# Moving the side work of an attention stage: output bias, input rows, combination and scatters

**Profiler page.** One profiled execution on the slowest core, in us unless ns is written; L12 is line 12 of the kernel. 1 busy time (PEld: TensorE's weight loads), 2 busy tenths in 40 slices (PEclk: granted clock), 3 DMA queues, 4 the chain that ended last, 5 costly groups with the idle time before them and its releaser, 6 DMA issues.

```text
span 1218.8 us, 32407 instructions
## 1 busy us (share of the span) xinstructions
PE 911.5 (75%) x12594; PEld 743.6 (61%) x12594; DVE 930.8 (76%) x2040; ACT 728.5 (60%) x1093; POOL 798.9 (66%) x737
## 2 busy tenths in 40 slices
PE   3301999888997797798798895987887787699940
PEld 2301998776765575576676674765665565588930
DVE  7887677886777689688689788867788866677744
ACT  2111776646775685685686784766565565567724
POOL 2087725726875786886786764688776587377755
PEclk9999999989998899998898998999889888899975
DMA  9432434319993000000000000000000000133333
GB/s 342 140 109 72 136 96 115 99 52 190 189 196 52 5 9 6 8 9 6 8 8 4 2 2 1 11 15 19 10 15 11 1 20 27 45 85 102 98 126 126
DMA packets 91778, 78.26 MB, mean 64 GB/s; under 512 B 7952, under 2 KB 81040, under 8 KB 91376
## 3 DMA queue, kind: packets, MB, share of 16 engines
q1 hardware_dynamic: 82272, 58.18, 20.1%
q0 software_dynamic: 8640, 17.78, 4.7%
q10 hardware_dynamic: 720, 0.23, 0.1%
HBM read 30.07 MB, written 46.09 MB: 62 GB/s over the span
## 4 chain that ended last, share of the span: by engine, by line
POOL 35%; PE 25%; DVE 20%; issue 13%; ACT 3%; DMA 2%; DVEq 0%; POOLq 0%; SPq 0%; ACTq 0%
POOL arena_a L1867 9%; POOL arena_a L1849 7%; POOL arena_c L1871 3%; POOL xs L835 3%; POOL xs L803 3%; POOL xhl L864 3%; DVE arena_b L1769 2%; PE bank L1447 2%; PE bank L1449 2%; PE bank L1448 2%; POOL arena_c L1870 2%; DVE arena_a L1727 1%; PE bank L963 1%; PE bank L1523 1%; PE bank L965 1%
## 5 line engine op out<-in xcount | busy, mean ns | idle before, releaser
L1849 POOL TENSOR_TENSOR arena_a<-arena_b,trig_rows 128x512 f32<-128x512 f32 x128 | 160.4, 1273 | 5.3 <-issue 5.3
L1867 POOL TENSOR_TENSOR arena_a<-arena_a 128x1024 f16<-128x1024 f32 x64 | 137.8, 2153 | 38.1 <-ACT arena_a L1635 37.1
L1635 ACT ACTIVATE arena_c<-arena_a 128x1024 f16<-128x1024 f32 x64 | 67.6, 1057 | 133.2 <-DVE arena_a L1727 133.2
L1752 DVE TENSOR_TENSOR arena_b<-bank,decay 128x512 f32<-128x512 f32 x128 | 82.4, 685 | 54.6 <-PE bank L1523 54.2
L1727 DVE SCALAR_TENSOR_TENSOR arena_a<-bank,trig_cols 128x512 f32<-128x512 f32 x128 | 82.3, 684 | 34.2 <-PE bank L1449 33.3
L1769 DVE TENSOR_TENSOR arena_b<-arena_b 128x1024 f16<-128x1024 f32 x64 | 103.8, 1622 | 4.9 <-ACT arena_b L1635 4.9
L1028 ACT ACTIVATE bank<-bank,s_pre 128x1024 f32<-128x1024 f32 x46 | 50.0, 1088 | 94.4 <-PE bank L965 94.2
L1635 ACT ACTIVATE arena_b<-arena_b 128x512 f16<-128x512 f32 x128 | 77.3, 627 | 47.9 <-DVE arena_b L1752 47.9
L1362 POOL DMA_INDIRECT ys<-arena_b,row_at x78 | 75.2, 965 | 37.5 <-issue 20.7
L835 POOL DMA_INDIRECT xs<-xhl,slot_idx x64 | 72.8, 1137 | 40.4 <-issue 40.4
L1870 POOL TENSOR_TENSOR arena_c<-arena_c 128x130 f16<-128x130 f32 x64 | 34.8, 543 | 93.9 <-ACT arena_c L1685 93.9
(11 more groups left out here) (326 smaller groups left out, 4251.5 us busy)
## 6 DMA issues: line engine op xcount, KB each, us to landing
xs<-blank SPq DMA_DIRECT2D x8, 2210.0 KB, 32.9
xs<-arena_c SPq DMA_DIRECT2D x2, 3072.0 KB, 18.1
arena_b<-xs SPq DMA_DIRECT2D x46, 128.0 KB
ys<-arena_b SPq DMA_DIRECT2D x46, 128.0 KB
arena_b<-xs SPq DMA_DIRECT2D x39, 130.0 KB
arena_a<-in_w_up SPq DMA_DIRECT2D x1, 2048.0 KB, 13.1
arena_b<-in_w_down SPq DMA_DIRECT2D x1, 2048.0 KB, 13.6
arena_a<-ys SPq DMA_DIRECT2D x4, 512.0 KB, 5.0
```

The source lines that it names most:

```text
L1635: nc.scalar.activation(dst, src, ACT.Copy, scale=scale).then_inc(done, 1)
L1752: i = nc.vector.tensor_tensor(probs[:, h * BLK:(h + 1) * BLK].rearrange("p (c i) -> p c i", c=TPB), ps_so[:, h, :].rearrange("p (c i) -> p ...
L1849: i = nc.gpsimd.tensor_tensor(q_trig[h], q_relu[h], trig_rows[:, bass.ds(u * BLK, BLK)], ALU.mult)
L1867: nc.gpsimd.tensor_tensor(q_lo, arena_a[:, 0:2 * BLK], q_hi, ALU.subtract).then_inc(a["q_lo_done"], 1)
```

**Old kernel.**

| what | value |
|---|---|
| time of the profiled execution | 1220.65 us |
| its span | 1218.8 us |
| attention, first to last addition of a finished block (starts at 379.4 and 1036.1 us; 7 blocks) | 656.7 us, 93.8 us a block, 11.7 us a step |
| busy over the span | TensorE 911.5, VectorE 930.8, ScalarE 728.5, GpSimd 798.9 us |
| the page's chain that ended last | GpSimd 35%, TensorE 25%, VectorE 20%, issue 13% |
| probs_lo, the subtraction of line 1769, all 64 | 103.8 us, mean 1622 ns |
| block 842 to 936 us (94 us) | VectorE 76.96, GpSimd 70.69, TensorE 74.77, ScalarE 56.77 us busy |
| second mixture and tail, 1100 us to the end (118.8 us) | GpSimd 79.29, VectorE 70.02, ScalarE 64.73 us busy |

**Reference program.**

```python
x = x + 0.5 * ffn(layernorm(x))        # 8 experts, the best 2 per token, result normalized, plus the layer's input
x = x + attn(layernorm(x))             # linear attention, 16 heads of 64, cosine and sine features, causal sums
x = x + 0.5 * ffn(layernorm(x))

def ffn(x):                            # x is the normalized row
    w = softmax(x @ gate_w.T + expert_bias); keep and renormalize the two largest
    out = sum_e w[e] * (gelu(x @ w_up[e].T) @ w_down[e].T)
    return layernorm(out) + x          # "+ x" is the input row that the change treats

def attn(x):                           # relu(q), relu(k), times cos and sin of the position
    num_t = qc_t @ cumsum(kc v)_t + qs_t @ cumsum(ks v)_t;  den_t alike
    return (num / max(den, 1e-6)) @ Wo + bo   # "+ bo" is the output bias
```

**Change tried.** add_bias adds the output bias to a block's rows in step 5 of that block itself, before the attention's result is added, in place of step 0 of the next block, behind it. add_input (x + normalized x, on GpSimd) is gone for the second mixture: each block's scale and shift are kept, and ScalarE rescales the 32 tiles of x_tok by 1 + scale late, one tile in each of the last 32 passes of the second mixture. The combination, all in step 0 of a block before, is split over steps 2, 3 and 4; the pieces that follow it move back by two or three steps each. Scatters of rows for the second mixture, all at the end of a step before, are split: one between q_lo and s_lo, one or two at the end.

```diff
@@ ln_power, ln_line, ln_apply
+            if r:
+                return in_rstdh[:, n * TPB:(n + 1) * TPB], in_shift[:, n * TPB:(n + 1) * TPB]
+            return rstdh[:], ln_shift[:]
...
-                act.wait_ge(f["x_sum"], 2 + n_was + 1)
@@ scatter_next (parts of one descriptor set each, was: tiles of two)
+        SCATTER = {}
+        for group, steps, more in ((0, [(5, hp) for hp in range(2, 8)] + [(6, hp) for hp in range(8)],
+                                    ((5, 3), (5, 6), (6, 2), (6, 6))),
+                                   (1, [(7, hp) for hp in range(2, 8)], ((7, 3), (7, 4), (7, 6), (7, 7)))):
+            part = 0
+            for step in steps:
+                behind = 2 if step in more else 1
+                SCATTER[step] = group, range(part, part + 1), range(part + 1, part + 1 + behind)
+                part += 1 + behind
...
-        def add_input(g, n):
-
-            g.wait_ge(ln_norm, turn(1, n) + 1)
-            x = x_tok[:, n * TPB:(n + 1) * TPB, :]
-            nc.gpsimd.tensor_tensor(x, x, xn_new[:], ALU.add).then_inc(f["x_sum"], 1)
@@ second_act
+            def input_line(t):
+                nc.scalar.activation(x_tok[:, t, :], x_tok[:, t, :], ACT.Identity, bias=in_shift[:, t:t + 1],
+                                     scale=in_gain[:, t:t + 1]).then_inc(in_done, 1)
+
+            ln_line(act, 1, NBLK - 1)
...
+                if p >= SECOND - NTILE:
+                    input_line(p - (SECOND - NTILE))
@@ second_dve
-            v.wait_ge(a["att_x"], NBLK)
+            v.wait_ge(a["att_sum"], NBLK + 1)
             ln_stats(v, 1, NBLK - 1)
             copy_in(1)
-            ln_apply(v, 1, NBLK - 1)
...
+                if p == 6:
+                    v.wait_ge(ln_rstd, len(LN_ORDER))
+                    nc.vector.tensor_scalar(in_gain[:], in_rstdh[:], 1.0, None, ALU.add).then_inc(gain_done, 1)
@@ attention_pe (the transposes of blocks 4 to 7)
-                if hp == 7:
-                    if 0 < n <= EARLY:
-                        ln_transpose(pe, 0, EARLY + n - 1)
+                if hp == 1 and 1 < n <= EARLY + 1:
+                    ln_transpose(pe, 0, EARLY + n - 2)
@@ attention_act
                         if hp == 2:
                             if n > 0:
                                 ln_line(act, 1, n - 1)
+                        if hp == 5:
                             if 0 < n <= EARLY:
                                 finish_line(act, EARLY + n - 1)
-                        if hp == 5:
-                            if 0 < n <= EARLY:
-                                ln_line(act, 0, EARLY + n - 1)
...
-                        if hp == 7:
-                            if 0 < n <= EARLY:
-                                ln_copy(act, 0, EARLY + n - 1)
+                        if hp == 0 and 1 < n <= EARLY + 1:
+                            ln_line(act, 0, EARLY + n - 2)
+                        if hp == 1 and 1 < n <= EARLY + 1:
+                            ln_copy(act, 0, EARLY + n - 2)
@@ attention_dve
-                        v.wait_ge(a["att_x"], n)
+                        v.wait_ge(a["att_sum"], n + 1)
                         ln_stats(v, 1, n - 1)
                 if 0 < n <= EARLY:
                     late = EARLY + n - 1
-                    if hp == 0:
-                        combine(v, late)
-                    if hp == 4:
+                    if 2 <= hp < 5:
+                        combine(v, late, (hp - 2,))
+                    if hp == 6:
                         finish_apply(v, late)
+                    if hp == 7:
                         v.wait_ge(f["fin_x"], late + 1)
                         ln_stats(v, 0, late)
-                if 1 < n <= EARLY + 1 and hp == 0:
+                if 1 < n <= EARLY + 1 and hp == 3:
                     ln_low(v, EARLY + n - 2)
@@ add_attention
+            v.wait_ge(a["att_x"], n + 1)
@@ attention_pool
-                wait_apart(g, a["att_sum"], p + 2)
+                g.wait_ge(ln_norm, turn(0, p) + 1)
...
+                        group, ahead, behind = SCATTER.get((n, hp), (0, (), ()))
+                        scatter_next(g, group, ahead)
                         g.wait_ge(a["s_hi_done"], s + 1)
...
-                        if hp == 0:
-                            if n > 0:
-                                add_bias(n - 1)
+                        if hp == 5:
+                            add_bias(n)
                         if hp == 1:
                             if n > 0:
                                 ln_power(g, 1, n - 1)
-                        if hp == 3:
-                            if n > 0:
-                                add_input(g, n - 1)
...
-                        if 0 < n <= EARLY and hp == 1:
+                        if 0 < n <= EARLY and hp == 4:
                             finish_power(g, EARLY + n - 1)
-                        if 0 < n <= EARLY and hp == 4:
+                        if 0 < n <= EARLY and hp == 7:
                             ln_power(g, 0, EARLY + n - 1)
+                        scatter_next(g, group, behind)
```

More of the change, by code:

```diff
@@ L206, in build @@
         ln_shift, fin_shift = sb("ln_shift", [P, TPB]), sb("fin_shift", [P, TPB])
+        in_rstdh, in_shift, in_gain = (sb(f"in_{n}", [P, NTILE]) for n in ("rstdh", "shift", "gain"))
         fmv = sb("fmv", [P, TPB, 2])
@@ L332, in build @@
         passed = sem("passed")
-        twin_done = sem("twin_done")
+        twin_done, gain_done, in_done = sem("twin_done"), sem("gain_done"), sem("in_done")
         blank_step, blank_in = sem("blank_step"), sem("blank_in")
@@ L465, in ln_stats, with columns @@
             i.then_inc(ln_mean, 1)
+        def columns(r, n):
+            if r:
+                return in_rstdh[:, n * TPB:(n + 1) * TPB], in_shift[:, n * TPB:(n + 1) * TPB]
+            return rstdh[:], ln_shift[:]
         def ln_power(g, r, n):
+            scale, shift = columns(r, n)
             g.wait_ge(ln_mean, turn(r, n) + 1)
@@ L472, in ln_power @@
             g.wait_ge(ln_step, 2 * turn(r, n) + 1)
-            nc.gpsimd.tensor_tensor(rstdh[:], var4[:], minus_half[:, 0:TPB], ALU.pow)
-            nc.gpsimd.tensor_scalar(ln_shift[:], mv[:, :, 0], -1.0, None, ALU.mult).then_inc(ln_step, 1)
+            nc.gpsimd.tensor_tensor(scale, var4[:], minus_half[:, 0:TPB], ALU.pow)
+            nc.gpsimd.tensor_scalar(shift, mv[:, :, 0], -1.0, None, ALU.mult).then_inc(ln_step, 1)
             g.wait_ge(ln_step, 2 * turn(r, n) + 2)
-            nc.gpsimd.tensor_tensor(ln_shift[:], ln_shift[:], rstdh[:], ALU.mult).then_inc(ln_rstd, 1)
+            nc.gpsimd.tensor_tensor(shift, shift, scale, ALU.mult).then_inc(ln_rstd, 1)
         def ln_line(act, r, n):
@@ L483, in ln_line @@
             if r_was:
-                act.wait_ge(f["x_sum"], 2 + n_was + 1)
                 act.wait_ge(xhl_lo, 2 + n_was + 1)
+            scale, shift = columns(r, n)
             for t in range(TPB):
-                i = nc.scalar.activation(xn_new[:, t, :], tile_of(x_tok, n, t), ACT.Identity, bias=ln_shift[:, t:t + 1],
-                                         scale=rstdh[:, t:t + 1])
+                i = nc.scalar.activation(xn_new[:, t, :], tile_of(x_tok, n, t), ACT.Identity, bias=shift[:, t:t + 1],
+                                         scale=scale[:, t:t + 1])
             i.then_inc(ln_norm, 1)
@@ L494, in ln_apply @@
             v.wait_ge(ln_hi, turn(r, n) + 1)
-            if turn(r, n) and LN_ORDER[turn(r, n) - 1][0]:
-                v.wait_ge(f["x_sum"], 2 + LN_ORDER[turn(r, n) - 1][1] + 1)
             for t in range(TPB):
@@ L792, in route_next, with scatter_next @@
             assert step[0] == SLOT_STEPS[g + 1], (g, step[0])
-        def scatter_next(g, group, tiles):
+        def scatter_next(g, group, parts):
             at, _, first = GROUPS[group]
-            if tiles[0] == 0:
+            if parts and parts[0] == 0:
                 g.wait_ge(twin_done, (4, 6, 8)[group])
@@ L800, in scatter_next @@
                 g.wait_ge(blank_in, 16 * 8)
[L801 to L805, removed]
+            for part in parts:
+                t, choice = divmod(part, 2)
+                nc.gpsimd.indirect_dma_start(
+                    d["xs2"], bass.IndirectOffsetOnAxis(slot_idx2[:, choice, at + t:at + t + 1], axis=0),
+                    source(first + t, 1, F32)[:, 0, choice, :], None).then_inc(scat2[group], 16)
+        SCATTER = {}
[7 more added lines that the diff above has]
+                part += 1 + behind
+            assert part == 2 * GROUPS[group][1]
         def stored(g, slot):
@@ L885, in finish_line, with combine, combine_first @@
             i.then_inc(f["fin_z"], 1)
-        def combine(v, q):
+        def combine(v, q, parts=range(3)):
             tile0 = (q % 8) * TPB
+            if 0 in parts:
+                combine_first(v, q, tile0)
+            if 1 in parts:
+                combine_second(v, q, tile0)
+            if 2 in parts:
+                combine_stats(v, q)
+        def combine_first(v, q, tile0):
```

(14 more changed lines are left out.)

**Effect.** Run time went down by 2.7%.

The changed kernel takes 1184.96 us (median of four runs, 1181.16 to 1189.64); the kernel before took 1218.4 us beside it. The ratio is 0.9731, 95% interval 0.9667 to 0.9795. In a second timing of the changed kernel the ratio was 0.9727 (0.9700 to 0.9753). The profiled span went from 1218.8 to 1187.8 us.

A forecast was written before the change was run, and what follows sets the result against it. The prediction took attention, 93.8 us a block, to be bound by a chain of steps over four engines, none full. Its terms, 16 + 7 + 9 - 2 = 30 us less, gave 1186 us, range 1166 to 1208.

The forecast's parts named there:

- the largest term: Blocks 1 to 4, step 0: splitting the combination into pieces was to return some 4 us a block, 16 us.
- The combination holds VectorE in the chain of step 0; cut up, it gives 16 us.: Blocks 1 to 4: the combination holds VectorE from 462.18 to 468.25 us; in pieces, some 4 of 6 us return each.
- in steps where VectorE has gaps: Attention, blocks 1 to 4: combination pieces of at most 2.8 us fit VectorE's gaps, returning some 4 us of 6.
- Less waiting and less work on GpSimd (the bias, the input rows, the statistics out of step 1), 7 us.: GpSimd in attention: less bias waiting, no input rows, finish_power out of step 1; 1 us a block, 7 us.
- 54.6 us of waiting: GpSimd's wait before the bias, ahead of the next q_lo; most of it was said to overlap late VectorE work.
- A scatter between q_lo and s_lo, less GpSimd work and earlier release avoid a third of the 26 us of stalls, 9 us.: Blocks 5 to 7: GpSimd's gapless run stretches probs_lo to 6.70 us; about a third of the excess is avoidable, 9 us.
- the 26 us of stalls: Attention: the 64 probs_lo instances took 103.8 us, 26 us more than 64 times the free 1.21 us.
- The rescaling on ScalarE costs 2 us.: Second mixture: 32 short rescaling instructions on ScalarE, about half busy there, lose 2 us.
- The way to the other side, seven new stalls of 5.5 us each: Attention: moved pieces keep GpSimd busy when probs_lo starts, taking back 38 us: 1223 us; slower by over 1%, chance 0.06.

**Why the prediction came out right, and which of its terms did not.**

The kernel takes 2.7% less time, for two causes. The first is where the scatters stand. In a step GpSimd runs five elementwise instructions (q_lo, two for s_lo, two q products) in 5.8 us without a gap. VectorE's subtraction for probs_lo (the low half of the masked scores), 1.21 us alone, can be held until that run ends: it took up to 7.4 us. A scatter between q_lo and s_lo makes a pause in the run. With all scatters at the end of the step the changed kernel took 1206.6 in place of 1185 us; with the new placement of the scatters alone the kernel before went from 1219.8 to 1203.1 us. The second is that the statistics, the lines and the sums of blocks 4 to 7 left the steps in which other side work already stood: with this chain and the combination back in their old steps the kernel took 1203.4 us and its blocks 1 to 4 370.2, against 352.4 us with the combination alone back (and 352.4 in the changed kernel). Against them stands a loss of 6.5 us behind attention.

The prediction was 1186 us, as a sum of four terms (-16, -7, -9, +2). (From 1214.8 us they make 1184.8, and it was put 1 us higher.) The total was right partly by luck: the largest term brought next to nothing, the loss was three times its term, and pieces that had no term of their own, or a small one, made up for both.

- *The combination holds VectorE in the chain of step 0; cut up, it gives 16 us.* Right on the symptom: step 0 of blocks 1 to 4 fell from 64.4 to 39.3 us together. Wrong on what the pieces do elsewhere: steps 2 and 3, where two of the three now stand, rose from 100.3 to 109.2 us (104.4 in a second profile). With the combination put back in one piece blocks 1 to 4 took the same 352.4 us (347.9 in the second profile), and the kernel 1186.4 us, at most some 5 us more. The step that failed was "in steps where VectorE has gaps": the gaps were there, but GpSimd was at its elementwise run in them and held the products of the combination as it holds probs_lo (3.93 us for what took 1.72 us once the gathers, too, stood between q_lo and s_lo). With the gathers there the split was worth 13 us. So the reasoning held only in a surrounding that the change did not have.
- *Less waiting and less work on GpSimd (the bias, the input rows, the statistics out of step 1), 7 us.* Three causes were put in one term. The bias gave nothing: put back, the kernel took 1181.6 us. Its 54.6 us of waiting was overlap, as the prediction said of most of it, and 22 us of it are now waiting for q_hi. The input rows gave 4 to 8 us by the timings. The statistics and the rest of the moved chain gave some 18 us in the profile (12 to 17 by the timings) and are what this term sized too small, although the prediction named the first of them.
- *A scatter between q_lo and s_lo, less GpSimd work and earlier release avoid a third of the 26 us of stalls, 9 us.* The mechanism was right for the scatter, the size was not. Over all 64 instances probs_lo fell only from 103.8 to 100.7 us: 9 us less in blocks 5 to 7 (47.9 to 38.9), 6 us more in blocks 1 to 4. Yet blocks 5 to 7 lost 14 us (12 in the second profile), and taken alone the new placement gave 17 us. So the time of probs_lo is no measure of what a step loses: three new stalls of 5.9 us in blocks 1 to 3 cost nothing when the bias was put back, and with the placement alone blocks 5 and 7 became 2.3 and 4.2 us shorter without a shorter probs_lo. What gave that part is open.
- *The rescaling on ScalarE costs 2 us.* The stretch behind attention grew by 6.5 us, and not by the rescaling: without the 32 instructions it was still 192.7 us (193.6 with them, 187.1 before). Its cause is a line that the prediction did not look at: the last block's normalization moved from VectorE to ScalarE, in front of the first gelu, where it waits 7.7 us and pushes the load of the gelu's table out of a wait. With it behind the first gelu, and the rescalings kept, the stretch was 188.2 us and the kernel 1177.6 us.
- *The way to the other side, seven new stalls of 5.5 us each*, did not come in the changed kernel: its longest probs_lo is 3.8 us. Such stalls are real: with all scatters at the end of the step there were six of 6.6 to 7.2 us, and the kernel was 22 us slower. But they need not cost their length, as the three with the bias put back show.

On the stall the Trainium skill ("SBUF — State Buffer", section "Who interferes with whom") says that a VectorE instruction with two SBUF inputs contends with a GpSimd instruction that reads SBUF. The traces agree: probs_lo has both inputs in SBUF and stretches, while the product of scores and decay, with one input in PSUM, keeps its mean of 684 to 685 ns in both kernels. The same page (section "SBUF: two separate sides") says that the one that starts first has the shared ports for the whole instruction and the other fully blocks. The traces differ in how long that lasts: probs_lo was held by five GpSimd instructions in a row, in cases with a record that begins ahead of all five, and here the measurement decides. In the changed kernel the indirect DMA of a scatter lets VectorE in. This would agree with the page's limit to a GpSimd instruction that reads SBUF if the DMA instruction reads nothing there; whether it does is not shown by a run here.

What stays open is which of the chain's moved pieces carries the 18 us; they were only put back together. Nor does a run separate the pause that the gathers make from the earlier start of q_lo that comes with moving them.

**What to carry to other kernels.**

Where VectorE and GpSimd both work out of SBUF, look for VectorE instructions whose time varies between instances (1.2 and 7 us here), and put a piece of GpSimd work that VectorE can pass, a scatter or a gather, inside the elementwise run that they wait for: moving the scatters gave 17 us alone, and moving the gathers as well another 7 to 10. Judge it by the steps' lengths and not by the time of the stalled instruction, and look at the place that the piece left: the gathers' move made step 6 of three blocks 1.7 to 2.6 us longer. A piece of side work moved to a step with a gap on its own engine may still wait for a neighbour that is late there, so judge a split by the sum of the steps that it leaves and enters, and try it again after the neighbour is fixed (at most 5 and then 13 us for the same split). At the border of two stages keep what waits for the last result behind the next stage's first instruction; with this and the gathers moved the kernel took 1169 us, 0.9625 of the time before.

**What the runs showed of the hardware.**

A VectorE instruction that meets a GpSimd one need not wait for that one alone: with GpSimd issuing without a gap, probs_lo was held through five instructions, 7.2 us in place of 1.21, and it ended 1.1 us behind the last of them. There are twelve such instances of 6.3 to 7.4 us in four of the kernels. But it is not always held so long. In step 2 of block 1 of the changed kernel probs_lo got in behind the second GpSimd instruction, with no pause between it and the third, which then lasted 1.93 us in place of 0.87 (start, length):

```profile
384.67 0.42 POOL L1909 TENSOR_TENSOR arena_c<-arena_c 128x130 f16<-128x130 f32 x1
385.04 1.93 POOL L1910 TENSOR_TENSOR arena_c<-arena_c 128x390 f16<-128x390 f32 x1
```

What decides between the two is not shown. The long stalls turn on and off with work elsewhere: with all scatters behind the steps of the changed kernel there were six in blocks 5 to 7, in the kernel before two, and a change to the scatters of blocks 5 to 7 alone brought one into block 3.

The holding works both ways, and it gives the same GpSimd instruction two lengths. The bias addition took 1.27 us in all eight instances of the kernel before and 2.25 in all eight of the changed one. In each of the long ones a VectorE subtraction with both inputs in SBUF (k_low, 128x1024) begins 0.14 to 0.25 us ahead of it, takes its 1.3 to 1.4 us, and the bias ends 1.1 us behind it. VectorE and then GpSimd, changed kernel:

```profile
423.73 1.36 DVE L1767 TENSOR_TENSOR arena_c<-arena_a,arena_c 128x1024 f16<-128x1024 f32 x1
```

```profile
423.97 2.24 POOL L1892 TENSOR_TENSOR x_tok<-x_tok,bo_row 128x512 f32<-128x512 f32 x1
```

With the gathers moved as well and the last normalization behind the first gelu, the same pair stands at the same distance, but GpSimd goes first, and VectorE is the one that is held:

```profile
414.48 2.58 DVE L1768 TENSOR_TENSOR arena_c<-arena_a,arena_c 128x1024 f16<-128x1024 f32 x1
```

```profile
414.71 1.26 POOL L1893 TENSOR_TENSOR x_tok<-x_tok,bo_row 128x512 f32<-128x512 f32 x1
```

Over the fourteen profiles of this case, every one of the 82 instances of the bias or input addition that last over 2.1 us has such a k_low that ends 1.0 to 1.2 us into it, and none of the 53 under 1.4 us has. A stretched instruction thus points at a partner on the other engine.
